# The tail of the edge stage in a vision block: earlier row statistics, work spread over four engines, state products among the convolution groups

### Which function is being tuned?

```python
gray = einsum('bchw,c->bhw', x, GRAY)                  # x: 16 x 3 x 256 x 256
edges = conv3x3(gray, scharr)                          # two filters, zero padding
h = abs(edges).sum(axis=filters) / 2                   # 16 images, 256 rows (tokens), 256 channels
z = layernorm(layernorm(h)) * gamma + beta
h = h + causal_conv_over_rows(z, K) + D * z            # K: 256 taps per channel, from 64 complex modes
h = h + w_down(silu(w_gate q) * (w_up q)),  q = quantized layernorm(h)
```

### Which lines change?

- The loop has 16 steps (`TAIL = NU`). For units 0 to 11 (`DIRECT = 12`) ACT takes the absolute values: one bank into SBUF (`maps`, in the Toeplitz slot that is loaded last but one), the other in place. DVE then adds the two with one instruction. ACT does this at the head of its step k, for unit k - 1, ahead of `high_gray` and `red`. Units 12 to 15 keep the reduction.
- Moments and seam transfers move to other steps: the moments of group 1 a step sooner, of group 2 from step 14 to 13, of group 3 from 16 to 15; `filter_parts` and `filter_states` go a step later.
- Group 3's chain goes to POOL. Group 4's stays on DVE, with three of its operands in PSUM bank 4.
- Units 11 and 15 are normalized and split on DVE alone (`token`, with a cast for `zhi`); ACT and POOL have the other 14, and their `z32` ring has three slots.
- POOL clears slots 0 and 1 after group 3's chain, before its seventh low half.
- Only `state(0)` stands in front of `near(0)`. `state(1)` to `state(3)` follow `near(0)` to `near(2)`, the others `near(4)`, `near(6)`, `near(8)`, `near(10)`. They use three banks. ACT's second weight sum waits for the third state sum.

```diff
-    NG_P = 3
+    NG_P = 4
+    DIRECT = 12
+    DVE_TOKENS = (11, 15)
+    ZR = UG - 1
-    PATCH_AT = (6, 9, 13, 15, 17)
-    STATS_AT = {7: ((0, 0),), 8: ((0, 1),), 10: ((1, 0),), 11: ((1, 1),), 14: ((2, 0), (2, 1)), 16: ((3, 0), (3, 1)), 17: ((4, 0), (4, 1))}
-    CHAIN_AT = (8, 11, 14)
-    TOKENS_AT = {10: (0,), 11: (1,), 12: (2,), 13: (3, 4), 14: (5,), 15: (6, 7), 16: (8, 9), 17: (10, 11, 12), 18: (13, 14, 15)}
+    PATCH_AT = {6: 0, 8: 1, 12: 2}
+    STATS_AT = {7: ((0, 0),), 8: ((0, 1),), 9: ((1, 0),), 10: ((1, 1),), 13: ((2, 0), (2, 1)), 15: ((3, 0), (3, 1))}
+    CHAIN_AT = {8: 0, 10: 1, 13: 2}
+    TOKENS_AT = {10: 0, 11: 1, 12: 2, 13: 3}
+    STATE_AT = {0: 1, 1: 2, 2: 3, 4: 4, 6: 5, 8: 6, 10: 7}
...
+            low_part(4)
+            low_part(5)
+            token_chain(3)
+            pool.wait_ge(s_nrp, NG_P)
+            pool.wait_ge(s_kpair, 1)
...
+            clear(0)
+            clear(1)
+            pool.wait_ge(s_zero, 4)
+            for i in range(6, len(ACT_TOKENS)):
+                low_part(i)
...
+            def magnitudes(u):
+                act.wait_ge(s_edge, u + 1)
+                if u >= 2:
+                    act.wait_ge(s_h, u - 1)
+                first, second = bank[2 * (u % 2)], bank[2 * (u % 2) + 1]
+                nc.scalar.activation(maps[:, u % 2], second, ACT.Abs).then_inc(s_abs, 1)
+                nc.scalar.activation(first, first, ACT.Abs).then_inc(s_abs, 1)
...
             for k in range(TAIL):
-                if k in PATCH_AT:
-                    patch(PATCH_AT.index(k))
+                if 1 <= k <= DIRECT:
+                    magnitudes(k - 1)
...
+            token(4)
+            token(5)
+            patch(3)
+            for i in range(6, 9):
+                token(i)
+            patch(4)
+            for i in range(9, len(ACT_TOKENS)):
+                token(i)
...
-            for i in range(3):
-                state(i)
-            pe.wait_ge(s_zlo, NU - 1)
-            pe.wait_ge(s_zlod, 1)
+            state(0)
+            pe.wait_ge(s_zlo, len(ACT_TOKENS))
+            pe.wait_ge(s_zlod, len(DVE_TOKENS))
...
-                if g % 2 == 0 and g // 2 + 3 < UB:
-                    state(g // 2 + 3)
+                if g in STATE_AT:
+                    state(STATE_AT[g])
...
+                if u < DIRECT:
+                    dve.wait_ge(s_abs, 2 * u + 2)
+                    V.tensor_tensor(dst, bank[2 * (u % 2)], maps[:, u % 2], op=ALU.add).then_inc(s_h, 1)
...
+                v, t, negative = (chain_bank[:, 8 * i:8 * i + count] for i in range(3))
...
+                dve.wait_ge(s_zd, i + 1)
+                V.tensor_copy(zhi[:, tokens_of(u), :], z32[:, ZR]).then_inc(s_zhd, 1)
...
+                if k == 14:
+                    filter_parts()
+                if k == 15:
+                    filter_states()
+            edge_sum(NU - 1)
+            token(0)
+            for half in range(2):
+                token_stats(NG_A - 1, half)
+            token_scales(NG_A - 1)
+            token(1)
             state_products(0)
-            state_products(1)
-            state_products(2)
```

More of the change, by code:

```diff
@@ L643, in _ @@
                 if k in CHAIN_AT:
[L644 to L655, removed]
+                    token_chain(CHAIN_AT[k])
+                if k in TOKENS_AT:
+                    low_part(TOKENS_AT[k])
+            low_part(4)
[3 more added lines that the diff above has]
+            pool.wait_ge(s_kpair, 1)
+            pool.wait_ge(s_seamd, 16)
+            pool.wait_ge(s_zlo, 6)
+            pool.wait_ge(s_glo, NU)
+            clear(0)
[3 more added lines that the diff above has]
+                low_part(i)
             pool.wait_ge(s_h, NU)
             pool.wait_ge(s_glo, NU)
[L658 removed]
+            pool.wait_ge(s_zlo, len(ACT_TOKENS))
             clear(4)
@@ new lines, in token @@
+            def token(i):
+                u = ACT_TOKENS[i]
+                g = [b > u for _, b in GROUPS].index(True)
+                if g < NG_P:
+                    act.wait_ge(s_nrp, g + 1)
+                else:
+                    act.wait_ge(s_nr, CHAIN)
+                if i >= ZR:
+                    act.wait_ge(s_zlo, i - ZR + 1)
+                for j in range(2):
+                    n = 2 * (u - GROUPS[g][0]) + j
+                    ins = nc.scalar.activation(z32[:, i % ZR, j, :], h[:, 2 * u + j, :], ACT.Identity, bias=nr[:, g % 3, 3, n:n + 1],
+                                               scale=nr[:, g % 3, 1, n:n + 1])
+                ins.then_inc(s_z, 1)
+                act.wait_ge(s_z, i + 1)
+                nc.scalar.activation(zhi[:, tokens_of(u), :], z32[:, i % ZR], ACT.Copy).then_inc(s_zhi, 1)
@@ L851, in _ @@
                     red(k + 3)
-                for u in TOKENS_AT.get(k, ()):
-                    token(u)
+                if k in PATCH_AT:
+                    patch(PATCH_AT[k])
+                if k in TOKENS_AT:
+                    token(TOKENS_AT[k])
+            token(4)
[6 more added lines that the diff above has]
+                token(i)
             def evict(g):
@@ L1023, in _ @@
             for k in range(TAIL):
-                if k < NU:
-                    edges(k)
+                edges(k)
                 if k == 3:
@@ L1371, in edge_sum @@
             def edge_sum(u):
[L1373 to L1376, removed]
+                dst = h[:, tokens_of(u), :].rearrange("p b w -> p (b w)")
+                if u < DIRECT:
+                    dve.wait_ge(s_abs, 2 * u + 2)
+                    V.tensor_tensor(dst, bank[2 * (u % 2)], maps[:, u % 2], op=ALU.add).then_inc(s_h, 1)
+                else:
+                    dve.wait_ge(s_edge, u + 1)
+                    V.tensor_reduce(dst, psum[:, 2 * (u % 2):2 * (u % 2) + 2, :].rearrange("p o n -> p n o"), axis=AX.X, op=ALU.add,
+                                    apply_absolute_value=True).then_inc(s_h, 1)
             def token_stats(g, half):
@@ L1395, in token_scales @@
                 dve.wait_ge(s_z, GROUPS[g - 3][1])
-                ch = Chain(dve, s_nr, CHAIN, g - NG_P)
-                v, y, t, d = (nr[:, g % 3, i, 0:count] for i in range(4))
+                ch = Chain(dve, s_nr, CHAIN, 0)
+                y, d = (nr[:, g % 3, i, 0:count] for i in (1, 3))
+                v, t, negative = (chain_bank[:, 8 * i:8 * i + count] for i in range(3))
                 mean, m2 = (token_moments[g % 2][:, 0:count, i] for i in (1, 2))
+                V.tensor_scalar(negative, mean, -1.0, None, ALU.mult)
@@ L1399, in token_scales @@
                 ch.step(V.tensor_scalar(v, m2, (1.0 + EPS) / ZS ** 2 / H, (EPS / ZS) ** 2, ALU.mult, ALU.add))
-                for ins in rsqrt_steps(v, y, nri[:, 0:count], t):
-                    ch.step(ins)
-                ch.step(V.scalar_tensor_tensor(out=d, in0=mean, scalar=-1.0, in1=y, op0=ALU.mult, op1=ALU.mult))
-                ch.end()
[L1405 to L1412, removed]
+                ch.step(V.tensor_scalar(y.bitcast(i32), v.bitcast(i32), -0.5, 1597463007.0, ALU.mult, ALU.add))
@@ new lines, in token_scales, with token @@
+                for _ in range(3):
+                    ch.step(V.scalar_tensor_tensor(out=t, in0=v, scalar=-0.5, in1=y, op0=ALU.mult, op1=ALU.mult))
+                    ch.step(V.tensor_tensor(t, t, y, op=ALU.mult))
+                    ch.step(V.scalar_tensor_tensor(out=y, in0=t, scalar=1.5, in1=y, op0=ALU.add, op1=ALU.mult))
+                ch.step(V.tensor_tensor(d, negative, y, op=ALU.mult))
+                ch.end()
+            def token(i):
+                u = DVE_TOKENS[i]
+                g = [b > u for _, b in GROUPS].index(True)
+                if g < NG_P:
+                    dve.wait_ge(s_nrp, g + 1)
+                for j in range(2):
+                    n = 2 * (u - GROUPS[g][0]) + j
+                    ins = V.tensor_scalar(z32[:, ZR, j, :], h[:, 2 * u + j, :], nr[:, g % 3, 1, n:n + 1], nr[:, g % 3, 3, n:n + 1],
@@ L1482, in _ @@
             for g in range(NG):
-                if g % 2 == 0 and g // 2 + 3 < UB:
-                    state_products(g // 2 + 3)
+                if g in STATE_AT:
+                    state_products(STATE_AT[g])
                 if g in (2, 6, 10):
```

75 lines of the change are left out of this document (31 added, 44 removed).

### What did one profiled run look like?

The page is one execution under the profiler, slowest core; times in us unless marked ns, Lnnn a source line. Parts: engine busy times, 40 slices in busy tenths (PEclk is TensorE's granted clock), DMA queues, the critical chain, the costliest instruction groups (busy, mean ns, idle before and its releaser), DMA issues.

```text
span 304.1 us, 5421 instructions
## 1 busy us (share of the span) xinstructions
PE 233.5 (77%) x1840; PEld 133.8 (44%) x1840; DVE 236.6 (78%) x413; ACT 164.8 (54%) x271; POOL 189.8 (62%) x315
## 2 busy tenths in 40 slices
PE   0599979799930289889797658659778889979974
PEld 0244435344400047667585513225445544645642
DVE  4789999999897555645462488969969978979892
ACT  5522122278675501674947318386597569658740
POOL 7543831569895599568662004585788588687771
PEclk9999999999977569999999966979999979999999
DMA  6999645460599929979992100305429462744667
GB/s 208 261 274 324 203 152 164 144 205 1 136 218 288 253 41 218 199 154 219 188 205 40 32 0 4 66 8 84 103 52 174 101 142 39 171 103 104 155 156 206
DMA packets 80233, 44.06 MB, mean 145 GB/s; under 512 B 44621, under 2 KB 79821, under 8 KB 80207
## 3 DMA queue, kind: packets, MB, share of 16 engines
q1 hardware_dynamic: 80200, 43.74, 61.8%
q10 hardware_dynamic: 10, 0.03, 0.0%
HBM read 29.31 MB, written 4.49 MB: 111 GB/s over the span
## 4 chain that ended last, share of the span: by engine, by line
DVE 34%; POOL 19%; issue 16%; PE 12%; ACT 7%; DMA 6%; SPq 5%; POOLq 0%; DVEq 0%; ACTq 0%
POOL toe L727 7%; DVE h L1374 4%; PE psum L1066 4%; POOL fr L530 4%; POOL h L743 3%; DVE ptm L1566 3%; DVE st L1386 3%; DVE psum L1363 3%; DMA h<-seam_rows 2%; ACT img L830 2%; DMA img<-in_x_dram 2%; DVE gray_b L1368 2%; DVE toe L1562 2%; DVE z L1428 2%; PE psum L1080 2%
## 5 line engine op out<-in xcount | busy, mean ns | idle before, releaser
L980 PE MATMUL psum<-mixed,bparts 128*128 128x512 f16 x288 | 66.6, 390 | 15.0 <-POOL mixed L611 11.0
L980 PEld LDWEIGHTS psum<-mixed,bparts 128*128 128x128 f16 x288 | 28.2, 99 | 51.4 <-issue 20.2
L727 POOL TENSOR_SCALAR toe<-toe,ptm 128x1024 f16<-128x1024 f32 x31 | 34.7, 1121 | 20.9 <-DVE ptm L1578 18.9
L913 ACT ACTIVATE raw<-psum,gsc 128x1024 f32<-128x1024 f32 x32 | 35.6, 1111 | 19.9 <-PE psum L1126 7.5
L1562 DVE TENSOR_TENSOR toe<-psum,raw 128x1024 f32<-128x1024 f32 x30 | 36.6, 1219 | 9.7 <-ACT raw L913 7.6
L1126 PE MATMUL psum<-wgT,mixed 128*128 128x512 bf16 x128 | 36.4, 411 | 9.9 <-ACT mixed L901 9.8
L1479 DVE SCALAR_TENSOR_TENSOR h<-psum,ksc,h 128x512 f32<-128x512 f32 x16 | 15.9, 995 | 29.5 <-PE psum L1080 29.4
L1566 DVE TENSOR_REDUCE ptm<-toe 128x1 f32<-128x1024 f32 x30 | 36.3, 1212 | 0.5
L1126 PE MATMUL psum<-wuT,mixed 128*128 128x512 bf16 x128 | 35.7, 405 | 0.0
L611 POOL TENSOR_TENSOR mixed<-gray_b,mixed 128x512 f16<-128x512 f32 x16 | 18.1, 1135 | 24.8 <-ACT mixed L800 24.6
L1145 PE MATMUL psum<-wdT,toe 128*128 128x256 f16 x256 | 33.2, 273 | 0.0
(11 more groups left out here) (226 smaller groups left out, 503.3 us busy)
## 6 DMA issues: line engine op xcount, KB each, us to landing
img<-in_x_dram SPq DMA_DIRECT2D x16, 768.0 KB, 6.4
toe<-filters SPq DMA_DIRECT2D x14, 512.0 KB, 6.6
out_dram<-h SPq DMA_DIRECT2D x32, 128.0 KB, 2.0
toe<-filters SPq DMA_DIRECT2D x14, 256.0 KB, 7.5
raw<-in_L_ffn_w_gate_dram SPq DMA_DIRECT2D x1, 1024.0 KB, 7.2
img<-in_L_ffn_w_up_dram SPq DMA_DIRECT2D x1, 1024.0 KB, 11.5
img<-in_L_ffn_w_down_dram SPq DMA_DIRECT2D x1, 1024.0 KB, 14.8
gray_b<-filters SPq DMA_DIRECT2D x2, 512.0 KB, 10.3
```

Source lines behind the costliest of these rows:

```text
L727: pool.tensor_scalar(pq[:, n % QR, :], prod[:, n % PR, :], ptm[:, 2, n % TR:n % TR + 1], HMAGIC, op0=ALU.mult, op1=ALU.add).then_inc(s_pq, 1)
L913: nc.scalar.activation(gate[:, c % 2].rearrange("p (j n) -> p j n", j=2), psum[:, 0:2, :], ACT.Silu, scale=gsc[:, 0, bass.ds(n, 1)]).then_ ...
L980: last = T.matmul(dst, bparts[:, bp, 3 * o + dx, :], gparts[:, u % PS, gp, :, dx:dx + H], start=(dx + i == 0), stop=(dx + i == 4))
```

### What were the times without the change?

| | |
|---|---|
| median of 3 runs | 309.56 us (307.76 to 310.01) |
| profiled execution, its own time | 305.96 us |
| its span, first to last instruction | 304.1 us |
| mean granted TensorE clock | 0.937 of full speed |
| busy: PE, DVE, POOL, ACT | 77%, 78%, 62%, 54% of the span |

### Did it help?

Run time went down by 3.1%.

The changed kernel takes **299.18 us** (median of four runs, 298.91 to 299.72) against 309.09 of the kernel before beside it: a ratio of 0.9686, with a 95% interval of 0.9654 to 0.9718. The forecast was 298.3. The profiled execution took 299.12 us, span 297.3. One more execution of the kernel before, profiled at a mean granted clock of 0.657, took 355.31 us; its times are used nowhere.

What follows compares the result with a forecast made beforehand. DVE bounds the edge stage to 59.5, a dependence chain the tail before 111, PE the rest. `near(0)` 14.7 us sooner and states +3.4 give -11.3 us off 309.56: 298.3 us (forecast 0.57), range 292 to 305.

Steps and rivals of the forecast that it cites:

- Bound and bottleneck: Edge stage: DVE bounds up to 59.5, then PE with 24.1 us of products, unchanged by the edit.
- Addition: Edge loop, units 0 to 11: addition at 0.63 us replaces reduction at 1.14; eight sums 4.1 us, net 3.2.
- Rivals C and D: C: DVE waits for ACT's passes, 308.2 us, chance 0.10; D: edge loop closes through ACT, 321 us, chance 0.05.
- The 0.9 us: Edge loop: DVE waits about 0.9 us before `mode_basis` for POOL's last mode product, taken off the 4.1 us gain.
- Moments of group 3: Tail, DVE: group 3's moments, half of 2.51 us, end at 79.9.
- rival B: Last chain on DVE: PSUM operands don't keep POOL away, steps meeting low halves cost 1.08 us; 302.4 us, chance 0.10.
- POOL's branch: Tail: group 3's chain takes 3.7 us, to 83.6; clears to 85.4; last low half ends at 96.0.
- DVE's branch: Tail: group 4's seam transfer goes out at 82.1, lands at 89.2; chain to 93.4, unit 15 to 96.3 at most.
- rival A: Tail: group 4's seam transfer takes 13.3 us among Toeplitz loads, `near(0)` 6.6 us later; 304.9 us, chance 0.18.
- States among the groups: Groups after `near(0)`: states moved there add PE work, +3.4 us, bounds 0 and 6.
- the first term: Groups: `state(1)` takes the place `state(3)` had, but early, while PE runs slowly: +1.3 us.
- Sum: Whole kernel: `near(0)` 14.7 us sooner, states +3.4, together -11.3 us, taken off the median 309.56.

Runs made afterwards that it cites:

- second profile of before: The kernel before, unchanged, profiled again: 308.42 us, span 306.6.

### Why was the prediction right, and where not?

- **Bound and bottleneck: right.** PE's last 24 us of products are unchanged (58.76 to 82.87), and DVE fills the time before.
- **Addition: the operation's price right, the term too large.** It takes 0.60 us to the next instruction instead of 1.14, and waits for ACT once (68.89). Rivals C and D are refuted. Eight sums give 4.3 us; 2.1 came through, where the prediction put 3.2.

  What took the rest are DVE steps between the sums that run beside POOL's `low_gray`: six, with 1.05, 1.69, 0.99, 1.35, 1.18 and 1.14 us where 0.24, 0.77, 0.29, 0.41, 0.65 and 0.17 are usual, 4.9 us too long together. In the second profile of before it is four steps (0.85, 0.94, 1.10 and 0.84, usually 0.17, 0.25, 0.42 and 0.15), 2.7 us. The difference, 2.1, and 2.1 of gain make 4.3 to within 0.1. The reduction reads PSUM and had covered part of each `low_gray`; the shorter sum sends the next step against it.

  The count follows the sum in every profile used here: four such steps, 2.7 us, in the five with reductions (the one that differs from the changed kernel by `DIRECT = 0` alone has 0.84, 0.94, 1.09 and 0.84), and six, 4.9 us, in the eight with additions. The 0.9 us that the prediction charged for DVE standing before the mode basis did not show as standing: DVE came there at 39.24 and POOL's last mode product ended at 39.21. Half of the 2.1 us, 1.06, had been lost ahead of that row, and by these rows DVE would without the loss have stood there for about as long (an estimate). So what the term lacked is the other half, behind it: 1.1 us.

  By the rule on the shared ports that the prediction weighed (the Trainium skill, "SBUF — State Buffer", section "SBUF: two separate sides") a step with two SBUF inputs waits for a POOL instruction that started first and reads SBUF to end. The trace agrees: the step at 29.57 took 1.69 us, to 31.26, with POOL's instruction running from 29.51 to 30.64; the same step takes 0.77 at 31.64 in the second profile of before. Five of the six steps have two SBUF inputs; the sixth is a copy. I applied the rule to the chain, where it favoured the change, and not to the edge loop, where it spoke against it.
- **Moments of group 3**: forecast 79.9, measured 81.4. The image came 1.4 us later than in the profile that the forecast started from, and the loop gave 1.1 less. `filter_parts` took only 2.2 us (76.24 to 78.4) where the earlier trace rows gave 3.8, as its steps now lie beside POOL's chain and not beside low halves and `low_gray`; of this 1.0 counts, as the next sum then stood 0.58 for PE. Two of the prediction's sums are off by a little: 68.4 + 1.14 + 2.5 for group 2's moments gives 72.0 and not 72.6, which moves 79.9 by some 0.2, and rival B's 90.4 + 5 x 1.08 + 8 x 0.2 gives 97.4 and not 97.6.
- **POOL's branch: the step that failed.** The prediction let POOL start group 3's chain when the moments were ready. Three low halves stand ahead of it in POOL's queue, from 79.14 to 82.5, so it began at 82.61, 1.2 us behind the moments. By the prediction's own times they would have ended at 79.7, just in time (group 2's moments at 72.6, a chain of 3.7 us, three low halves of 1.13); group 2's moments ended at 74.9 and its chain took 4.2 us, and nothing in the sum carried that on. Group 3's chain took 4.3 us instead of 3.7, the last low half 1.53 instead of 1.14, and the steps between 0.4 more: 2.6 us in all. With the moments 1.5 late, 96.0 + 1.5 + 2.6 = 100.1, which is POOL's end. Ring and ACT behaved as described: five units from 90.14 to 98.47, 8.3 us. The kernel that takes the clears and a low half out of the way moved the bound to DVE; that is the test of this step.
- **DVE's branch: right in its length, 2.8 us late.** From the transfer's issue to its end it took 14.2 us (84.86 to 99.07), as forecast (82.1 to 96.3). The last sum ended at 84.05 and not at 82.1, and ACT, busy with a unit, issued the transfer 0.8 us behind it. The seam transfer of group 4 took some 7 us (issue 84.86, moments at 91.93), so rival A is refuted for this kernel, though the kernel that holds loads back shows that the transfer does lose time beside them. The chain took 2.4 us, all 13 steps at 0.15 to 0.17 beside low halves. Rival B is refuted, and the chain in SBUF shows the counterpart.
- **States among the groups: +3.5 us, forecast +3.4, in part by luck.** Each state is 1.3 us at full clock and `state(1)` 2.6 at half. `near(0)` with the state behind it took 4.4 us instead of 3.4 in the second profile of before, so the first term is +1.0 where I put 1.3. The two extra states cost 1.3 each where I put 1.4 and 0.7. The last one's 0.7 was too small. PE waited for no Toeplitz block, and its waits for ACT stayed as in the earlier trace rows, so none of the last state was hidden:

```profile
PE psum L1115 <- ACT mixed L893: 6.8, 6, 1.4
```

- **Sum.** Forecast -14.7 + 3.4 = -11.3. Against the second profile of before it is -12.7 + 3.5 = -9.2, and -9.9 in the medians. `near(0)` came 3.8 us behind its forecast: 1.5 from the moments and 2.6 from POOL, less 0.3 because DVE's branch had been forecast 0.3 behind POOL's. The kernel before itself is 1.9 later in its second profile, which leaves 2.0. Taking the difference off the median instead of off the profiled time (305.96) was the choice that held: that execution lay 3.6 us under the median, of which its early image explains 1.8. That 298.3 lies within 0.9 us of the measured time is luck in part: the change is 1.4 us smaller than forecast, and the median of the kernel before came out 0.5 us lower with its fourth run.

Two parts were not tried alone: the third bank in the kernel before without the new order of the states, and GpSimd's fourth chain without the new order of the tail. What each of them is worth stays open.

### What carries over to other kernels?

Before an instruction is made shorter, look at what runs on the other engine beside it: an operation that keeps clear of POOL may be what hides POOL's instruction from the next one. When a chain moves to another engine, its start is set by that engine's queue, read from the program's order, and not the moment when its input is ready. And compare two profiles first at a row that the change can't touch, such as the landing of an early load; the difference there belongs to neither kernel.

### What did the runs show of the hardware?

- Small DVE steps, on 4 elements a partition, take 1.01 us instead of 0.16 when their operands are all in SBUF and they meet a POOL subtraction of 1.15 us (the kernel with the chain in SBUF); with one operand in PSUM they stay at 0.17 (the changed kernel).
- A cast from SBUF to SBUF is stretched too: unit 15's took 1.42 us beside POOL's low half, and 0.43 in unit 11, beside none. So is a copy of 8 numbers a partition: 1.14 us beside `low_gray` (48.45 in the changed kernel), 0.15 beside none.
- State products with one operand in PSUM are divided. Two took 1.29 us together at 94.14 in the kernel that holds a load back, beside POOL's low halves; one alone took 1.89 at 104.66 in the changed kernel, beside POOL's `h<-h,bias`. No run separates the cause.
- After a rest of PE the granted clock stood at 0.50 in the first 4 us of the groups in the changed kernel; in the second profile of before, where three states ran just ahead of `near(0)`, it was 0.77 in the same stretch.
